# Local attention stack: the inverse roots of the q and k norms, seeded on ScalarE

**Profile.** How to read it: one execution, slowest core, us unless ns; L and a number is a source line. 1 busy time by engine, 2 the same in 40 slices (tenths; PEclk the granted TensorE clock), 3 DMA queues, 4 the chain that set the end, 5 groups by cost and what they waited for, 6 DMA issues and landing times. The chain is left out here.

```text
span 6656.3 us, 212423 instructions
## 1 busy us (share of the span) xinstructions
PE 5814.7 (87%) x78176; PEld 3437.3 (52%) x78176; DVE 5445.3 (82%) x9914; ACT 4031.7 (61%) x8862; POOL 2855.6 (43%) x3081
## 2 busy tenths in 40 slices
PE   6996888888889888888888888868999949998888
PEld 2443556555556555555565556633444423434555
DVE  7886999999999999999999999977666568874444
ACT  3664677777777777777777777745444435662221
POOL 1323666666666666666666666620211212230000
PEclk8998999999999999999999999989999978999999
DMA  3110222222222222222222222214222121110000
GB/s 76 42 37 22 73 57 58 71 60 58 59 69 62 60 62 69 57 57 71 63 56 59 69 60 60 59 55 150 72 74 67 50 55 42 40 33 29 0 0 13
DMA packets 326522, 370.40 MB, mean 56 GB/s; under 512 B 80208, under 2 KB 219600, under 8 KB 325584
## 3 DMA queue, kind: packets, MB, share of 16 engines
q1 hardware_dynamic: 325584, 357.87, 20.9%
HBM read 115.64 MB, written 39.85 MB: 23 GB/s over the span
## 5 line engine op out<-in xcount | busy, mean ns | idle before, releaser
L1611 POOL TENSOR_TENSOR rot_local<-raw_local,tab_local 128x512 f32<-128x512 f32 x768 | 1254.2, 1658 | 133.2 <-ACT raw_local L1813 119.4
L1652 PE MATMUL pA_local<-wqkv_local,xsT_local 128*128 128x512 f32 x2304 | 1196.0, 615 | 79.7 <-issue 60.6
L1619 POOL TENSOR_TENSOR qk_local<-qk_local,inv_local 128x1024 f32<-128x1024 f32 x384 | 733.2, 1909 | 1089.0 <-DVE inv_local L1975 905.2
L1936 DVE TENSOR_TENSOR qk_local<-raw_local,tab_local 128x512 f32<-128x512 f32 x768 | 1059.9, 1399 | 3.2 <-ACT raw_local L1813 3.2
L1853 ACT ACTIVATE pr_local<-pS_local,mx_local 128x64 f32<-128x64 f32 x3072 | 648.1, 366 | 69.4 <-DVE mx_local L1987 68.5
L1813 ACT ACTIVATE raw_local<-pA_local 128x512 f32<-128x512 f32 x768 | 459.1, 640 | 378.1 <-PE pA_local L1652 357.4
L1981 DVE TENSOR_TENSOR qk_local<-qk_local,rot_local 128x1024 f32<-128x1024 f32 x384 | 654.8, 1705 | 6.0
L857 DVE TENSOR_REDUCE peaks_low_rank<-ring_low_rank 128x1 f32<-128x512 f32 (+3 forms) x608 | 398.2, 663 | 268.2 <-PE ring_low_rank L743 156.1
L943 ACT ACTIVATE prob_low_rank<-s_low_rank 128x1024 f32<-128x1024 f32 (+3 forms) x384 | 310.1, 811 | 418.8 <-PE s_low_rank L793 387.7
L1652 PEld LDWEIGHTS pA_local<-wqkv_local,xsT_local 128*128 128x128 f32 x2304 | 372.6, 192 | 256.8 <-issue 213.2
L1686 PEld LDWEIGHTS pT_local<-ident,qk_local 128*128 128x128 f32 x3072 | 363.1, 143 | 261.4 <-issue 164.8
(11 more groups left out here) (404 smaller groups left out, 12106.3 us busy)
## 6 DMA issues: line engine op xcount, KB each, us to landing
v_local<-vt_local SPq DMA_DIRECT2D x3072, 64.0 KB
scratch_low<-split_low_rank SPq DMA_DIRECT2D x64, 384.0 KB, 2.6
k_low_rank<-scratch_low SPq DMA_DIRECT2D x128, 128.0 KB
q_low_rank<-scratch_low SPq DMA_DIRECT2D x32, 384.0 KB
k_mha<-scratch_mha SPq DMA_DIRECT2D x96, 96.0 KB
wqkv_local<-in_local_wqkv SPq DMA_DIRECT2D x36, 256.0 KB, 4.1
k_rope<-scratch_mha SPq DMA_DIRECT2D x96, 96.0 KB
q_low_rank<-scratch_low SPq DMA_DIRECT2D x32, 256.0 KB
```

Of the source, the lines that this page charges most:

```text
L1611: ins_ = pool.tensor_tensor(ro[:, :, m * half:(m + 1) * half], rw[:, :, (1 - m) * half:(2 - m) * half], sine, ALU.mult)
L1619: pool.tensor_tensor(part, part, inv[:, m, :].unsqueeze(2).broadcast_to([P, H, DH]), ALU.mult).then_inc(scaled[m].sem, 1)
L1652: pe.matmul(bank_of(now, "p", j)[:], xsT[a.s % 4][:, 0:P], wqkv[:, j * CW:(j + 1) * CW], start=True, stop=True) \
L1936: dve.tensor_tensor(qk[a.s % 2][:, j, :].rearrange("p (h d) -> p h d", d=DH), raw[:, j, :].rearrange("p (h d) -> p h d", d=DH), table, ALU ...
```

**Starting point.**

| what | value |
|---|---|
| time before, median of 3 (lowest to highest) | 6653.15 us (6652.44 to 6653.36) |
| the profiled execution: own time, span | 6658.01 us, 6656.3 us |
| busy over the span | PE 87%, DVE 82%, ACT 61%, POOL 43% |
| mean granted TensorE clock | 0.965 |
| DVE in the 40 slices of the span, busy tenths | 7886999999999999999999999977666568874444 |
| the local stack, by those slices | about the 5th to the 27th |
| DVE idle before its groups of instructions, 1000 to 3800 us, the largest | 36.6 us, ahead of the normalisation of the attention (L1943) |
| ACT, one softmax exponential of 128x64 (L1853) | 366 ns, x3072 |
| ACT idle ahead of the softmax exponentials, waiting for DVE's maxima | 68.5 us over the span |
| ACT, one table load (L1885, L1888) | 1283 ns |

**Task.**

```python
def l2norm(t):
    return t / jnp.maximum(jnp.linalg.norm(t, axis=-1, keepdims=True), 1e-12)

def attn_layer(x, Wqkv, qs, ksc, Wo):
    q, k, v = jnp.split(x @ Wqkv, 3, -1)      # then split in 16 heads of 64
    q = l2norm(q) * qs
    k = l2norm(k) * ksc
    q = q * cos * scale + rotate_half(q) * sin * scale
    k = k * cos * inv + rotate_half(k) * sin * inv
    out = local_attention(q, k, v)            # windows of 32, look back one
    return out @ Wo

for i in range(DEPTH):                        # DEPTH = 6
    x = attn_layer(shift_tokens(x), Wqkv[i], q_scale[i], k_scale[i], Wo[i]) + x
    x = ffn_layer(shift_tokens(x), ...) + x
```

**Patch.** The roots' count of operations on DVE goes from eight to four. `sizes`, the clamp of the sums of squares, is moved up behind the second sum. ACT gets `seeds`, a logarithm and an exponential with scale -0.5, behind its second eviction of V (`value(now, 1)`) and ahead of the softmax exponentials. One Newton step on DVE (`roots`) stays where the chain was. The table loaded outside gelu is that of the logarithm; the softmax exponentials use it as well. Core of the diff:

```diff
@@ -1354,9 +1354,7 @@
 
 
 MADE = 20
-ROOT = 8
-MAGIC, NEAR_A, NEAR_B, SIZE = 1595998201.0, 2.414, 6.243999408, 36.06488151
-I32 = mybir.dt.int32
+ROOT = 3
 
 
 def local_stack(c, stream):
...
@@ -1853,6 +1851,13 @@
                     ins_ = act.activation(pr[:, p, h, :], pS[:, h, p, :], ACT.Exp, bias=mx[:, h * HP + p:h * HP + p + 1])
                 ins_.then_inc(exp_ready.sem, 1)
 
+            def seeds(a):
+                need(act, sized, a, 1)
+                need(act, rooted, a, 0)
+                act.activation(logs[:], size[:], ACT.Ln).then_inc(seeded.sem, 1)
+                need(act, seeded, a, 1)
+                act.activation(seed[:], logs[:], ACT.Exp, scale=-0.5).then_inc(seeded.sem, 1)
+
             def step(now, more, later):
                 a, b1, b2, g = now.a, now.b1, now.b2, now.g
                 if a:
...
@@ -1885,17 +1890,18 @@
                     act.preload_act_table(ACT.Gelu)
                     for f in range(NF):
                         gelu(now, f)
-                    act.preload_act_table(ACT.Exp)
+                    act.preload_act_table(ACT.Ln)
                 if a and (now.s < TB - 1 or more):
                     fetch(Tile_(a.n, a.s + 1) if now.s < TB - 1 else Tile_(a.n + 1, 0), later)
                 if a:
                     value(now, 1)
+                    seeds(a)
                 if b1:
                     exponentials(b1, 0)
                     exponentials(b1, 1)
 
             b1_ = b1
-            act.preload_act_table(ACT.Exp)
+            act.preload_act_table(ACT.Ln)
             fetch(Tile_(0, 0), False)
             walk_batches(act, step)
 
...
@@ -1947,32 +1953,28 @@
 
             def squares(a, m):
                 need(dve, sq_ready, a, 2 * m + 2)
-                need(dve, rooted, a, 1 - ROOT)
+                need(dve, sized, a, 0)
                 dve.reduce_sum(ssq[:, m, :], sq[:, 2 * m:2 * m + 2, :].rearrange("p a (h d) -> p (a h) d", d=DH), AX.X) \
                     .then_inc(summed[m].sem, 1)
 
             def roots(a):
+                need(dve, scaled[0], a, 0)
+                need(dve, scaled[1], a, 0)
+                need(dve, seeded, a, 2)
+                flat = inv[:].rearrange("p a h -> p (a h)")
+                dve.tensor_tensor(turn_a[:], seed[:], seed[:], ALU.mult).then_inc(rooted.sem, 1)
+                need(dve, rooted, a, 1)
+                dve.tensor_tensor(turn_b[:], turn_a[:], size[:], ALU.mult).then_inc(rooted.sem, 1)
+                need(dve, rooted, a, 2)
+                dve.scalar_tensor_tensor(out=flat, in0=turn_b[:], scalar=3.0, in1=seed[:], op0=ALU.subtract, op1=ALU.mult) \
+                    .then_inc(rooted.sem, 1)
+
+            def sizes(a):
                 need(dve, summed[0], a, 1)
                 need(dve, summed[1], a, 1)
-                need(dve, scaled[0], a, 0)
-                need(dve, scaled[1], a, 0)
-                ch = Chain(dve, rooted, a.turn)
-                flat = inv[:].rearrange("p a h -> p (a h)")
-                ch.link(dve.tensor_scalar(size[:], ssq[:].rearrange("p a h -> p (a h)"), 1e-24, SIZE, ALU.max, ALU.mult))
-                ch.wait()
-                ch.link(dve.tensor_scalar(seed[:].bitcast(I32), size[:].bitcast(I32), -0.5, MAGIC, ALU.mult, ALU.add))
-                ch.wait()
-                ch.link(dve.tensor_tensor(turn_a[:], seed[:], seed[:], ALU.mult))
-                ch.wait()
-                ch.link(dve.tensor_tensor(turn_b[:], turn_a[:], size[:], ALU.mult))
-                ch.wait()
-                ch.link(dve.scalar_tensor_tensor(out=near[:], in0=turn_b[:], scalar=NEAR_A, in1=seed[:], op0=ALU.subtract, op1=ALU.mult))
-                ch.wait()
-                ch.link(dve.tensor_tensor(turn_a[:], near[:], near[:], ALU.mult))
-                ch.wait()
-                ch.link(dve.tensor_tensor(turn_b[:], turn_a[:], size[:], ALU.mult))
-                ch.wait()
-                ch.link(dve.scalar_tensor_tensor(out=flat, in0=turn_b[:], scalar=NEAR_B, in1=near[:], op0=ALU.subtract, op1=ALU.mult))
+                need(dve, rooted, a, 0)
+                dve.tensor_scalar(size[:], ssq[:].rearrange("p a h -> p (a h)"), 1e-24, 4.0, ALU.max, ALU.mult) \
+                    .then_inc(sized.sem, 1)
 
             def add_turned(a, m):
                 need(dve, rot_ready, a, m + 1)
...
@@ -2050,6 +2052,7 @@
                     add_turned(a, 0)
                     cosine(a, 3)
                     squares(a, 1)
+                    sizes(a)
                 if g and now.stage == 2:
                     hidden(now, 0)
                     hidden(now, 1)
```

More of the change, by code:

```diff
@@ L1387, in local_stack @@
         ssq = sb("ssq", [P, 2, H])
-        size, seed, near = (sb(n, [P, 2 * H]) for n in ("size", "seed", "near"))
+        size, seed, logs = (sb(n, [P, 2 * H]) for n in ("size", "seed", "logs"))
         turn_a, turn_b = sb("turn_a", [P, 2 * H]), sb("turn_b", [P, 2 * H])
@@ L1417, in local_stack @@
         summed = [G(f"ssq_summed{m}") for m in range(2)]
-        rooted = G("qk_rooted", ROOT)
+        rooted, sized, seeded = G("qk_rooted", ROOT), G("qk_sized"), G("qk_seeded", 2)
         added, scaled = ([G(f"{n}{m}") for m in range(2)] for n in ("rot_added", "qk_scaled"))
@@ L2091, in local_stack @@
             s.end(DEPTH)
-        for s in (xsT_ready, proj, raw_ready, sq_ready, u_ready, rot_ready, v_copied, *summed, rooted, *added, *scaled,
+        for s in (xsT_ready, proj, raw_ready, sq_ready, u_ready, rot_ready, v_copied, *summed, rooted, sized, seeded, *added, *scaled,
                   q_turned, q_copied, k_turned, k_copied, ktail, s_done, maxd, exp_ready, totd, inv_ready, PT_done,
```

**Estimate beforehand.** The prediction took DVE to set the pace in the local stack; savings and losses over four stages summed to 1.0 us a group, 48 us over 48 groups, giving 6605 us, range 6545 to 6655.

**After the run.** The kernel now needs 7.1% more time.

The changed kernel takes 7124.7 us (median of 4 runs, 7120.81 to 7126.28) against 6652.8 us before: a ratio of 1.071, 95% interval 1.0692 to 1.0729. It is 472 us slower, and the forecast was 6605 us.

A forecast was written before the change was run, and what follows sets the result against it.

The forecast's parts named there:

- The table loads stay two for each feed-forward group: On ACT in the local stack: the added logarithm and exponential, some 0.7 us together, bring no further table loads.
- The softmax exponentials start 0.7 us later, TensorE and DVE wait: Strongest slower route: next evictions follow late; 0.8 us lost in stages 1 and 2 each, 6730 us; chance of slower 0.11.
- DVE sets the pace: In the local stack: nearly all DVE slices show nine tenths or more, and the 1.73 us root chain lies wholly on it.
- Seeds in time in stages 3 and 0, late in stage 1, about even in stage 2; 48 us saved: Per tile: 0.85 us saved in stages 3 and 0, 0.8 lost in 1, 0.1 saved in 2; 48 groups.
- the forecast's terms: Seeds against DVE's roots: stage 1 loses 0.8 us, stage 2 saves 0.1 us, against 0.85 us where nothing is waited for.
- 0.85 us in a tile: DVE's saving without new waits: 1.73 us chain less 0.2 for the operation behind the sums and 0.68 for three left.

**Why the prediction was wrong.**

The main cause of the measured outcome is ACT's table loads. With the table set that holds both functions named, and nothing else altered, the changed kernel took 6673.9 us in place of 7124.7: the 336 loads of 1283 ns that the change brings are 451 of its 472 us.

**"The table loads stay two for each feed-forward group": wrong, and the step that failed.** The diff preloads the table of the logarithm, and the forecast, like the description of the change, took it for one that serves the exponential too. The profile has a load in front of each logarithm (but those in stage 1) and in front of each of the seeds' exponentials, nine for four tiles in place of two. The Trainium skill, "ScalarE: Activation LUTs", section "Table sets: the hidden batching unit", says that the set `natural_log_exp_and_others` holds both functions, so that a logarithm and then an exponential need one load. The runs agree where that set is named (no load at either), and show that a preload by the function `Ln` didn't bring it in. The same page of the Trainium skill, section "What ACT_TABLE_LOAD costs", gives 1283 ns for a load, as in every row here, and some 1380 ns of drain with every switch to a different set. No such drain is in this trace: V's eviction ends at 2060.76, the load starts at 2060.77 and ends at 2062.05, the logarithm starts at 2062.07. A switch took 1.3 us here, and the measurement decides.

**"The softmax exponentials start 0.7 us later, TensorE and DVE wait" was named as the strongest way to a slower kernel: the route was right, its size was not.** They started 2.98 us behind V's eviction in three of four tiles and 1.56 us behind it in the fourth. Two runs, each measured once, speak for this route and against DVE's 530 us of waiting for the seeds. The loads alone in the kernel before, with no seeds to wait for, cost 353 us. And with the second load moved behind the seeds DVE's wait fell by 200 us, to 330, while the kernel took 7120.0 us in place of 7124.7. The changed kernel took 121 us more than the loads alone, and no run takes these apart, so that a part of them through DVE's wait for the seeds isn't excluded; what the traces show is that TensorE's wait for the softmax weights is 86 us longer and its wait for DVE's gate product 38 us (56.4 against 18.3). TensorE runs its step in order, from the transposes of the softmax weights to the last projection; ACT evicts that projection and takes the next exponentials, and only some 4 us of other matmuls (6 in stage 3) fill the time. TensorE's wait ahead of the transposes went from 146.8 to 538.7 us.

**Not foreseen: the clock.** Behind many of the longer waits the granted clock was 0.50 for a while, two projections then took 1.81 us in place of 1.02, and over the span TensorE was busy 170 us longer with the same matmuls. In the kernel before, one load in each tile, 246 us of loads, cost 128 us, and 336 loads, 431 us, cost 353: the last 185 us cost 225. Slack that was used up explains why the first loads cost less than their length. That the last cost more than theirs goes with TensorE's busy time, 140 us longer at a mean clock of 0.940 in place of 0.962; the clock's share of the loss is not shown by a run of its own.

**"DVE sets the pace": half right.** With three root operations fewer, 130 us by the rows, and nothing on ACT, the kernel gained 70 us, 54%. DVE's slices of nine tenths didn't show that part of any saving turns into waiting for TensorE, itself busy in eight to nine tenths: DVE's wait ahead of the normalisation of the attention grew from 58.1 to 106.7 us in that run. The value of DVE's saving was mis-sized by this.

**"Seeds in time in stages 3 and 0, late in stage 1, about even in stage 2; 48 us saved": the stages came out so once the loads were gone, the worth of the saving did not.** The four stages are the four tiles of a feed-forward group. In one group DVE then waited for the seeds 0.86 us in stage 1, 0.57 in stage 2, 0.30 in stage 3 and not at all in stage 0, and 98 us over the span; the forecast's terms hold 1.65 us for stage 1 and 0.75 for stage 2, 115 us in 48 groups. DVE's own saving was smaller than 0.85 us in a tile. From the start of the eight operations to the start of what follows it was 1.65 us (2016.13 to 2017.78; the forecast saw no overlap there, it is 0.08 us), and of the three left 0.56 us (2037.63 to 2038.19). The clamp moved up costs 0.42 us, not 0.2, as it waits for the sum right ahead of it: what follows starts 0.33 us behind the end of that sum (2034.28 against 2033.95), and started 0.09 us ahead of it before (2014.93 against 2015.02). That is 0.67 us in a tile, 129 us, and less the 98 us of waiting 31 us, where the forecast had 48.

What the forecast left out is what such a saving is worth and what the two small operations cost. An estimate from the runs: 54% of 31 us is 17 us gained, and the small operations, added alone to the kernel before, cost 31 us; together 14 us slower. Measured without the loads: 23 us slower (ratio 1.0039, 1.0026 to 1.0051). The 9 us between stay open. One wait that grew is TensorE's for DVE's gate product, from 28.3 to 57.0 us; the moved clamp stands ahead of that product in DVE's order, but no run moves it back alone. Even with the right table the faster kernel of the forecast is not there.

**What to carry to other kernels.**

Before a second function goes onto ACT in a loop, count the table loads in the built program: asked for by function, the logarithm and the exponential each got a load of its own here, and with the table set asked for by name neither did. Ask of a new ACT operation what is queued behind it, not only who waits for its result; here the queue behind it fed TensorE. Where two engines are both near nine tenths, don't count what is taken off one of them in full; here 54% of it came through. And look at TensorE's longest waits: here its clock was at half behind many of them.

**What the runs showed of the hardware.**

A table load took 1283 ns in every group of its rows, whichever set it brought in, and the activation behind it started within 0.02 us. A load of the table that was already there took its full 1283 ns as well, in the kernel before with one load added in each tile:

```profile
L1893 ACT ACT_TABLE_LOAD x192 | 246.3, 1283 | 3.4
```

Behind a TensorE wait of 2.88 us the granted clock fell from 1.00 to 0.50 (1.2 GHz) in the windows that followed, and two projections took 1.81 us in place of 1.02; behind a wait of 1.88 us, in the kernel with one load, it stayed at 1.00. That pair is no rule: in the changed kernel the clock was at 1.00 behind a wait of 3.54 us and at 0.50 behind one of 1.82 us.
